# Graph network on one core: expansions twelve pairs ahead, five pairs of edge one-hots, and an earlier look-up

## The chip, the cores and the metric

The kernel runs on one core of a Trainium2 chip. The metric is the device time of one execution in microseconds (us), and the median of several runs is compared. One further execution of each kernel is recorded by the profiler; its rows are the ones shown here. A kernel has five instruction streams: PE (TensorE, matrix multiplications; its weight loads are listed as PEld), DVE (VectorE, elementwise work and reductions), ACT (ScalarE, activation functions), POOL (GpSimd, which here issues the indirect DMAs that gather rows) and SP (SyncE, which here issues the other DMAs). They meet only through semaphores.

## The reference

The input is a graph of 3125 nodes with 256 channels and 103125 directed edges (a loop at each node among them), sorted by their end node. Layer 0 is a graph attention with 8 heads, followed by an MLP; layer 1 is a second attention, normalised over the edges that leave a node. Cut to what matters:

```python
q, k, v = feat @ Wq.T + bq, feat @ Wk.T + bk, feat @ Wv.T + bv      # 8 heads of 32
score = clip(einsum('ehd,ehd->eh', q[dst], k[src]) / sqrt(32), -10, 10)
ex = exp(score - segment_max(score, dst)[dst])
alpha = ex / segment_sum(ex, dst)[dst]
wv = segment_sum(alpha[:, :, None] * v[src], dst)
x = feat + wv @ Wp.T + bp
...
z = leaky_relu(proj_s[src] + proj_t[dst])
e = (z @ W_attn.T)[:, 0]
alpha = exp(e - segment_max(e, src)[src]) / denom[src]
out = segment_sum(feature[src] * alpha[:, None], dst) @ W_fc.T + b_fc
```

Each layer is followed by a layer norm over its input plus its output.

## The kernel before, in words

The edges are cut into tiles of 128, and the tiles into **visits** of G = 30 tiles, which are PAIRS = 15 pairs of tiles. A visit covers edges that end in a window of at most 128 nodes; there are 27 visits. Three passes go over the visits: pass one is the attention of layer 0 (about 120 to 1400 us), then comes the MLP with its norms, pass two computes the scores of layer 1 (about 1710 to 2975 us), and pass three sums its messages (about 2985 us to the end). The change touches passes one and three.

**Pass one.** The engines run the same pairs at different distances from the pair whose messages are summed. For one pair p of visit v:

- POOL gathers the keys and values of the pair's 256 source nodes with two indirect DMAs, one a tile (`gather_pair`, L827). Ahead of them it waits for a free slot, which is the messages of the pair 15 earlier (L832), and for the expansion of the pair LEAD = 5 earlier (L836).
- ACT makes node one-hots, half by half of three pairs: distances (L1225) and their Relu (L1230). PE's `expand` (L957) multiplies them with the visit's rows of q (`visit_rows`) into one of FLIGHT = 5 PSUM banks `px`. The bank is free once the products of the pair five earlier are made (`mul1`). Ahead of p = 0 it waits for the visit's rows, which SP loads, ahead of each third pair for the node one-hots.
- DVE makes products (L1566, which wait for the expansion and the gather), scores (L1572), a clip (L1576) and messages (L1582, which wait for the exponentials). In its step p stand: clip p+3, products p+6, scores p+4, messages p. In steps 1 to 5 a part of the finish of the earlier visit stands ahead of these; the first part, "acc" (L1597), waits until all 15 sums of that visit are done.
- ACT's step p: exponentials p (L1250, which wait for the clip and for the sum of the pair five back), node work, edge distances p+1 (L1237), edge one-hots p-1 (L1244). The edge one-hots lie in a ring of RING = 3 pairs, so L1244 waits for the sum of the pair three back.
- PE's `sum_pair` (L969) multiplies messages and exponentials with the edge one-hots and adds into `pa` (the first EARLY = 8 pairs) or the last bank of `px`.

PE's order is the loop of `visits`: sum p, then expansion p + AHEAD, with AHEAD = 9; the last nine of a visit belong to the next one. The order on every engine is written out by hand.

**Pass three.** DVE's `sums(v)` makes 30 weighted one-hots for the visit (L1983: 16 for pairs 0 to 7, then `late_added`, L2003, then 14 for pairs 8 to 14). Then it prepares the look-up of the next visit: `low_onehots` (L1918, one operation that waits for the row `lo_row`, which SP loads with L739 once the sums of the visit before are done), `high_onehots` (L1925, three), the `output` of the visit before, and `reciprocals` (L1935, L1937), which wait for PE's `look`. PE's loop is `sum_rows` p (L1139), with `look(v + 1)` (L1147, 18 small matmuls) after p == 9. The `found` reciprocals go into the next visit's weights, so the next visit's sums cannot start before them.

Of the kernel before, what the change touches and what calls it, by code (L numbers as in the profile page):

```python
# [8 lines left out]
ACT = mybir.ActivationFunctionType  # L9
# [8 lines left out]
C = 256  # L18
H = 8
# [6 lines left out]
W = -(-N_NODES // P)  # L26
# [9 lines left out]
PAIRS = G // 2  # L36
SLOTS = S // 2
FLIGHT = 5
AHEAD = 9
LEAD = 5  # L40
RING = 3
R = 2 * RING
# [27 lines left out]
def build(nc, io):  # L70

    ctx = ExitStack()
    with ctx:
        def sb(name, shape, dt=F32):
            return ctx.enter_context(nc.sbuf_tensor("sb_" + name, shape, dt))
# [121 lines left out]
        xs = msg[:].rearrange("p j c -> p (j c)")[:, 0:NB * C].rearrange("p (s c) -> p s c", s=NB)  # L197
        hn = sb("hn", [P, NB, C])
        tr = sb("tr", [P, NB, KC, P])
        xt = tr  # L200
        stats0 = prod[:, 2, 0:6 * NB].rearrange("p (s n) -> p s n", s=NB)
        mv0 = prod[:, 2, 6 * NB:8 * NB].rearrange("p (s n) -> p s n", s=NB)
# [218 lines left out]
        def flight(p):  # L421

            return 2 * (p % RING), 2 * (p % RING) + 1

        def places(p):
            return slice(2 * (p % RING), 2 * (p % RING) + 2)
# [482 lines left out]
        def _(pe):  # L909
# [34 lines left out]
            def expand(L, width, parity, v, p):  # L944

                if p == 0:
                    pe.wait_ge(node_in[L], v * 16 + 16)
                if p % RING == 0:
                    pe.wait_ge(hot_t[L], v * HALVES + p // RING + 2)

                if L == 0:
                    pe.wait_ge(mul1, v * PAIRS + p + 1)
                else:
                    pe.wait_ge(slots_free[1], v * PAIRS + p + 1 + PAIRS - RING)
                for i in (0, 1):
                    into = px[:, p % FLIGHT, i * C:i * C + width] if L == 0 else px[:, 2 * (p % RING) + i, 0:width]
                    mm = pe.matmul(into, hots_t[:, 2 * p + i, :], flat(visit_rows[:, bass.ds(parity, 1), 0:width]), start=True, stop=True)  # L957
                mm.then_inc(expd[L], 1)

            def sum_pair(v, p, earlier):  # L960
                pe.wait_ge(hot[0], v * PAIRS + p + 4)
                pe.wait_ge(slots_free[0], v * PAIRS + p + 1 + PAIRS)
                if p == 0:
                    pe.wait_ge(opened, v + 1)
                if p == EARLY and earlier is not None:
                    pe.wait_ge(nd, earlier * ND + NDS["acc"])
                into = pa if p < EARLY else px[:, FLIGHT]
                for i, j in enumerate(flight(p)):
                    mm = pe.matmul(into[:, 0:C + H], onehot[:, j, :], sums_in[:, 2 * (p % FLIGHT) + i, :], start=(p % EARLY == 0 and i == 0), stop=True,  # L969
                                   skip_group_check=True)  # L970
                mm.then_inc(summed, 1)

# [23 lines left out]
            def visits(v, earlier=None, last=False):  # L996

                parity, = value()
                for p in range(PAIRS):
                    if not last and p + AHEAD == PAIRS:  # L1000
                        fetch(v + 1)
                        after, = value()
                    sum_pair(v, p, earlier)
                    if p + AHEAD < PAIRS:
                        expand(0, C, parity, v, p + AHEAD)
                    elif not last:
                        expand(0, C, after, v + 1, p + AHEAD - PAIRS)
                    if earlier is not None and p == 4:
                        sums_carried(earlier)
                    if earlier is not None and p == 6:  # L1010
                        sums_transposed(earlier)
                    if earlier is not None and p == 11:
                        sums_projected(earlier)
# [152 lines left out]
            def sums(v, earlier=None):  # L1166

                for p in range(PAIRS):
                    if p == 0:
                        pe.wait_ge(early_added, v + 1)  # L1170
                    if p == EARLY and earlier is not None:
                        pe.wait_ge(gv, earlier * GV + GVS["agg"])
                    sum_rows(v, p)
                    if earlier is not None and p == 3:
                        out_transposed(earlier)
                        agg_carried(v)
                    if earlier is not None and p == 6:
                        out_projected(earlier)
                    if p == 9:
                        look(v + 1)  # L1180

            pe.wait_ge(ea, 1)
# [10 lines left out]
        def _(act):  # L1193
# [21 lines left out]
            for L in (0, 1):  # L1215
                act.sem_inc(far[L], 1)
                act.sem_inc(hot_t[L], 1)
            act.sem_inc(hot[0], RING)

            def node_distances(L, v, h):  # L1220

# [18 lines left out]
            def edge_onehots(v, p):  # L1240

                act.wait_ge(far_e, v * PAIRS + p + 1)
                act.wait_ge(summed, v * PAIRS + p + 1 + FLIGHT - RING)
                act.activation(onehot[:, places(p), :], away[:, places(p), :], ACT.Relu, bias=1.0, scale=-1.0).then_inc(hot[0], 1)  # L1244

            def exps(v, p):

# [149 lines left out]
        def _(dve):  # L1397
# [571 lines left out]
            def sums(v, earlier=None):  # L1969
                t0 = visit_value(dve, "tile", v)  # L1970
                ex = e_all[:, bass.ds(t0, LOOKED)].rearrange("p (c j) -> p c j", c=THIRDS)
                exs = ex_g[:].rearrange("p (c j) -> p c j", c=THIRDS)
                dve.tensor_scalar(shift_hot[:], iota[:], moved[:, bass.ds(v, 1)], None, ALU.is_equal).then_inc(dgs, 1)
                dve.tensor_scalar(dst_g[:], ndst_f[:, bass.ds(t0, G)], -1.0, n_tab[:, bass.ds(v, 1)], ALU.mult, ALU.subtract).then_inc(dgs, 1)
                dve.tensor_copy(exs[:, 0:2, R:SPAN], ex[:, 0:2, R:SPAN]).then_inc(dgs, 1)
                dve.wait_ge(found_set, v + 1)
                dve.tensor_tensor(exs[:, :, 0:R], ex[:, :, 0:R], found, ALU.mult).then_inc(dgs, 1)
                dve.wait_ge(dgs, v * len(DGS) + len(DGS))

                def weighted(pairs):  # L1980
                    for p in pairs:
                        for j in (2 * p, 2 * p + 1):
                            ins = dve.tensor_scalar(weights[:, j, :], iota_n[:], dst_g[:, j:j + 1], ex_g[:, j:j + 1], ALU.is_equal, ALU.mult)  # L1983
                        ins.then_inc(hot[1], 1)

                weighted(range(EARLY))
                if earlier is not None:
                    late_added(earlier)
                weighted(range(EARLY, PAIRS))
                low_onehots(v + 1)  # L1990
                high_onehots(v + 1)
                if earlier is not None:
                    output(earlier)
                reciprocals(v + 1)

                dve.wait_ge(slots_free[2], v * PAIRS + EARLY + PAIRS)
                dve.tensor_copy(agg[:, 0:C], pa[:, 0:C]).then_inc(early_added, 1)
# [85 lines left out]
```

## Time and profile before

| what | us |
| --- | --- |
| median of 3 runs | 3593.77 |
| lowest and highest | 3590.82, 3594.24 |
| the profiled execution's own time | 3595.89 |
| its span, first to last instruction | 3594.1 |
| busy PE, DVE, POOL, ACT | 2453.4, 2167.2, 2003.5, 1157.3 |

The mean granted clock of TensorE over the span is 0.809 of full speed. Busy time is the time in which an engine executes; waiting for a semaphore, register work and the issue of DMAs by SP are not counted. A row of a timeline gives the start, the duration, engine, line and operation, and in brackets how long the engine stood idle before it and what ended that. "issue" there means that the profile shows nothing that it waited for, "remote" a releaser that the profile could not name.

### The profile page before, as it was taken

The numbers are of one execution on the slowest core, as the hardware profiler recorded it, in microseconds if no ns is written. First come the engines' busy times: TensorE is split into PE (matmuls) and PEld (weight loads), VectorE is DVE, ScalarE is ACT, GpSimd is POOL, SyncE is SP. The second block draws the span as 40 slices with busy tenths as digits, with TensorE's granted clock in tenths as the row PEclk, the third lists the DMA queues.
The fourth block names the chain that finished last, engine by engine and source line by source line (L and its number), as shares of the span: only waits on it lengthen the run. The fifth ranks groups of instructions, "written<-read, shape, count | busy, mean of one in ns | idle before, by whom it ended". The sixth has DMA issues, their size and how long they took to land.

```text
span 3594.1 us, 52711 instructions
## 1 busy us (share of the span) xinstructions
PE 2453.4 (68%) x9841; PEld 1881.5 (52%) x9842; DVE 2167.2 (60%) x6477; ACT 1157.3 (32%) x2751; POOL 2003.5 (56%) x1970
## 2 busy tenths in 40 slices
PE   7577777777777776998455555555555545887787
PEld 3355555566555554785343434444434434766665
DVE  5366666666666667222455555556555556877786
ACT  0355555555555553443212222222222200111111
POOL 0466666666666667001666666666656654555554
PEclk8788898988889887998666666667766666999899
DMA  5666666766666664113777777777777766676675
GB/s 194 197 194 198 195 196 198 199 200 194 197 197 194 198 197 133 44 45 100 213 210 208 213 211 207 214 208 209 209 210 210 211 195 218 218 229 218 215 233 170
DMA packets 358620, 691.82 MB, mean 192 GB/s; under 512 B 77382, under 2 KB 239936, under 8 KB 358571
## 3 DMA queue, kind: packets, MB, share of 16 engines
q0 software_dynamic: 134784, 425.63, 41.6%
q1 hardware_dynamic: 212122, 249.76, 22.2%
q10 hardware_dynamic: 11664, 15.87, 1.3%
q8 instruction: 20, 0.33, 0.0%
q14 instruction: 30, 0.24, 0.0%
HBM read 593.54 MB, written 97.52 MB: 192 GB/s over the span
## 4 chain that ended last, share of the span: by engine, by line
PE 32%; issue 19%; DVE 17%; another core or an unknown queue 14%; ACT 6%; DVEq 4%; ACTq 4%; DMA 1%; SPq 1%; POOL 0%; POOLq 0%
PE ps_px L957 13%; PE ps_px L969 3%; DVE sb_prod L1775 3%; ACT sb_bits L1237 3%; PE ps_pn L1098 3%; PE ps_px L1049 3%; DVE sb_room L1983 2%; PE ps_px L1060 2%; DVE sb_wide L1767 2%; DVEq L386 2%; PE ps_pa L1139 2%; ACTq L1237 2%; ACT sb_onehot L1244 2%; PE ps_px L1076 1%
## 5 line engine op out<-in xcount | busy, mean ns | idle before, releaser
L957 PE MATMUL ps_px<-sb_room 128*128 x3240 | 1092.1, 478 | 428.4 <-DVE sb_low_dots L1768 180.3
L957 PEld LDWEIGHTS ps_px<-sb_room 128*128 128x128 f32 x3240 | 761.1, 244 | 649.3 <-DVE sb_low_dots L1768 207.6
L827 POOL DMA_INDIRECT sb_ring<-proj_rows,sb_idx x324 | 315.4, 973 | 446.6 <-PE ps_px L957 346.0
L1225 ACT ACTIVATE sb_room<-sb_bits,sb_nn_tab 128x768 f32<-128x768 int16 x270 | 250.8, 929 | 896.2 <-PE ps_px L957 647.7
L827 POOL DMA_INDIRECT sb_ring<-kv_rows,sb_idx x324 | 341.8, 1055 | 246.2 <-issue 173.6
L827 POOL DMA_INDIRECT sb_w<-narrow_rows,sb_idx x324 | 309.1, 954 | 173.5 <-issue 83.8
L969 PE MATMUL ps_px<-sb_wide,sb_onehot 128*128 128x264 f32 x756 | 261.5, 478 | 186.0 <-issue 111.8
L969 PE MATMUL ps_pa<-sb_wide,sb_onehot 128*128 128x264 f32 x864 | 272.4, 443 | 148.2 <-ACT sb_onehot L1244 83.4
L1237 ACT ACTIVATE sb_bits<-sb_iota_w,sb_ndst_f 128x128 bf16<-128x128 f32 x810 | 282.3, 390 | 131.5 <-issue 123.2
L1775 DVE SCALAR_TENSOR_TENSOR sb_prod<-sb_wide,ps_pa 128x256 f32<-128x256 f32 x750 | 282.2, 413 | 30.7 <-issue 30.7
L969 PEld LDWEIGHTS ps_px<-sb_wide,sb_onehot 128*128 128x128 f32 x756 | 166.3, 232 | 253.2 <-issue 181.4
L827 POOL DMA_INDIRECT sb_room<-kv_rows,sb_idx x216 | 222.3, 1029 | 117.2 <-issue 56.2
L969 PEld LDWEIGHTS ps_pa<-sb_wide,sb_onehot 128*128 128x128 f32 x864 | 173.4, 213 | 216.6 <-issue 169.0
L1244 ACT ACTIVATE sb_onehot<-sb_bits 128x256 f32<-128x256 bf16 x405 | 164.4, 406 | 379.3 <-remote 280.6
L1572 DVE TENSOR_REDUCE sb_score<-sb_prod 128x16 f32<-128x512 f32 x405 | 273.3, 675 | 0.0
L827 POOL DMA_INDIRECT sb_w<-feat_rows,sb_idx x162 | 164.3, 1014 | 189.5 <-PE ps_px L1139 66.2
L1098 PE MATMUL ps_pn<-sb_room 128*128 128x75 bf16 x810 | 131.2, 311 | 173.4 <-DVE sb_room L1752 72.0
L1139 PE MATMUL ps_pa<-sb_slots,sb_room 128*128 128x256 f32 x540 | 173.3, 474 | 95.0 <-DVE sb_room L1983 52.2
L1983 DVE TENSOR_SCALAR sb_room<-sb_iota_n,sb_dst_g,sb_ex_g 128x128 f32<-128x128 f32 x810 | 217.1, 359 | 18.6 <-issue 17.6
L1230 ACT ACTIVATE sb_room<-sb_room 128x768 f32<-128x768 f32 x270 | 221.1, 828 | 6.4 <-issue 6.3
L1098 PEld LDWEIGHTS ps_pn<-sb_room 128*128 128x128 bf16 x810 | 108.0, 145 | 211.7 <-DVE sb_room L1752 77.2
L827 POOL DMA_INDIRECT sb_slots<-proj_rows,sb_idx x162 | 159.6, 985 | 100.8 <-remote 43.6
(283 smaller groups left out, 4015.0 us busy)
## 6 DMA issues: line engine op xcount, KB each, us to landing
sb_bits<-dst_short SPq DMA_DIRECT2D x280, 192.0 KB
x_edges<-sb_ring SPq DMA_DIRECT2D x54, 768.0 KB
sb_slots<-x_edges SPq DMA_DIRECT2D x54, 768.0 KB
x_edges<-sb_slots SPq DMA_DIRECT2D x27, 768.0 KB
sb_w<-x_edges SPq DMA_DIRECT2D x27, 768.0 KB
sb_msg<-lo_rows SPq DMA_DIRECT2D x28, 576.0 KB
kv_rows<-sb_slots ACTq DMA_DIRECT2D x25, 256.0 KB, 2.3
sb_ring<-kv_rows,sb_idx POOLq DMA_INDIRECT x324
```

The costliest lines, as they stand in the source:

```text
L827: pool.indirect_dma_start(out=out[:, i, :], out_offset=None, in_=rows, in_offset=bass.IndirectOffsetOnAxis(ap=idx[:, 2 * p + i:2 * p + i + ...
L957: mm = pe.matmul(into, hots_t[:, 2 * p + i, :], flat(visit_rows[:, bass.ds(parity, 1), 0:width]), start=True, stop=True)
L969: mm = pe.matmul(into[:, 0:C + H], onehot[:, j, :], sums_in[:, 2 * (p % FLIGHT) + i, :], start=(p % EARLY == 0 and i == 0), stop=True, ski ...
L1098: mm = pe.matmul(pn[:, 0:3 * W], lo_hot[:, :, j], hi_ex[:, :, :, j].rearrange("p a n -> p (a n)"), start=False, stop=True, skip_group_chec ...
L1139: mm = pe.matmul(into, weights[:, 2 * p + i, :], x_slots(p)[:, i, :], start=(i == 0 and p % EARLY == 0), stop=True, skip_group_check=True)
L1225: act.activation(hots_t[:, half(h), :], drow[:, h], ACT.Abs, bias=nn_tab[:, bass.ds(v, 1)]).then_inc(far[L], 1)
L1230: act.activation(hots_t[:, half(h), :], hots_t[:, half(h), :], ACT.Relu, bias=1.0, scale=-1.0).then_inc(hot_t[L], 1)
L1237: ins = act.activation(away[:, j, :], iota_w[:], ACT.Abs, bias=ndst_f[:, bass.ds(t0 + (2 * p + i), 1)])
L1244: act.activation(onehot[:, places(p), :], away[:, places(p), :], ACT.Relu, bias=1.0, scale=-1.0).then_inc(hot[0], 1)
L1572: dve.tensor_reduce(score[:, p % FLIGHT], prod[:, p % 3].rearrange("p (j h d) -> p j h d", j=2, h=H), AX, ALU.add).then_inc(red1, 1)
L1775: ins = dve.scalar_tensor_tensor(out=prod[:, p % 3, i * C:i * C + C], in0=zbuf[:, 2 * (p % FLIGHT) + i, 0:C], scalar=0.0, in1=attn_high, o ...
L1983: ins = dve.tensor_scalar(weights[:, j, :], iota_n[:], dst_g[:, j:j + 1], ex_g[:, j:j + 1], ALU.is_equal, ALU.mult)
```

## The change

- AHEAD goes from 9 to 12, and in PE's loop the expansion of pair p+12 now stands ahead of the sum of pair p.
- The ring of edge one-hots grows from three pairs to five: two more pairs lie in `tr[:, 3]` and `tr[:, 4]`, which the first stage uses for the transposed input. ACT's edge one-hots then wait for the sum five pairs back, and ACT waits once, ahead of pass one, until the first stage has used all of its input (`xt_used`).
- In pass three PE's look-up moves from after pair 9 to after pair 7, and DVE's `low_onehots(v + 1)` moves ahead of the weights of pairs 8 to 14.

```diff
-AHEAD = 9
+AHEAD = 12
...
+        hot_pairs = [onehot[:, 2 * i:2 * i + 2, :] for i in range(RING)] + [tr[:, RING + i] for i in range(FLIGHT - RING)]
...
-                for i, j in enumerate(flight(p)):
-                    mm = pe.matmul(into[:, 0:C + H], onehot[:, j, :], sums_in[:, 2 * (p % FLIGHT) + i, :], start=(p % EARLY == 0 and i == 0), stop=True,
+                for i in (0, 1):
+                    mm = pe.matmul(into[:, 0:C + H], hot_pairs[p % FLIGHT][:, i, :], sums_in[:, 2 * (p % FLIGHT) + i, :], start=(p % EARLY == 0 and i == 0), stop=True,
...
-                    sum_pair(v, p, earlier)
                     if p + AHEAD < PAIRS:
                         expand(0, C, parity, v, p + AHEAD)
                     elif not last:
                         expand(0, C, after, v + 1, p + AHEAD - PAIRS)
+                    sum_pair(v, p, earlier)
...
-                    if p == 9:
+                    if p == EARLY - 1:
                         look(v + 1)
...
             act.sem_inc(hot[0], RING)
+            act.wait_ge(xt_used, W)
...
-                act.wait_ge(summed, v * PAIRS + p + 1 + FLIGHT - RING)
-                act.activation(onehot[:, places(p), :], away[:, places(p), :], ACT.Relu, bias=1.0, scale=-1.0).then_inc(hot[0], 1)
+                act.wait_ge(summed, v * PAIRS + p + 1)
+                act.activation(hot_pairs[p % FLIGHT], away[:, places(p), :], ACT.Relu, bias=1.0, scale=-1.0).then_inc(hot[0], 1)
...
                 weighted(range(EARLY))
                 if earlier is not None:
                     late_added(earlier)
+                low_onehots(v + 1)
                 weighted(range(EARLY, PAIRS))
-                low_onehots(v + 1)
                 high_onehots(v + 1)
```

In the changed kernel line numbers are one higher behind `hot_pairs` and two higher behind ACT's new wait. The order of the instructions at three places follows; a row gives the line, the operation, its tiles and, behind an x, how many stand there one after the other.

PE in pass one, from the start of a visit in the loop, before (`ps_pa` collects sums, `ps_px` holds expansions, `sb_onehot` and `sb_tr` are edge one-hots, `sb_room` node one-hots and rows; ISA and REGISTER_ALU are waits and their numbers):

```order
L962 REGISTER_ALU
L964 REGISTER_ALU
L969 MATMUL ps_pa<-sb_wide,sb_onehot 128x264 x2
L949 ISA
L952 REGISTER_ALU
L957 ISA
L957 MATMUL ps_px<-sb_room 128x256 x2
```

The same place after the change:

```order
L953 ISA
L958 ISA
L958 MATMUL ps_px<-sb_room 128x256 x2
L962 REGISTER_ALU
L963 REGISTER_ALU
L965 REGISTER_ALU
L970 MATMUL ps_pa<-sb_wide,sb_onehot 128x264 x2
```

The visit's first sum, with its waits (L962 to L965), now stands behind the wait of the expansion of pair 12 for products (L953).

DVE in pass three, from the first 16 weights of a visit, before (`sb_room` takes the weights, `sb_bits` the one-hots of the look-up, `sb_msg` holds the low rows):

```order
L1983 TENSOR_SCALAR sb_room<-sb_iota_n,sb_dst_g,sb_ex_g 128x128 x16
L2002 ISA
L2003 TENSOR_TENSOR sb_agg<-sb_agg,ps_px 128x256
L1983 TENSOR_SCALAR sb_room<-sb_iota_n,sb_dst_g,sb_ex_g 128x128 x14
L1917 ISA
L1918 TENSOR_SCALAR sb_bits<-sb_msg,sb_hn 128x2304
```

And after the change:

```order
L1985 TENSOR_SCALAR sb_room<-sb_iota_n,sb_dst_g,sb_ex_g 128x128 x16
L2004 ISA
L2005 TENSOR_TENSOR sb_agg<-sb_agg,ps_px 128x256
L1919 ISA
L1920 TENSOR_SCALAR sb_bits<-sb_msg,sb_hn 128x2304
L1985 TENSOR_SCALAR sb_room<-sb_iota_n,sb_dst_g,sb_ex_g 128x128 x14
```

The low one-hots and their wait for the low rows (L1919) now have the 14 weights behind them.

PE in pass three, the middle of a visit, before (pair by pair; `sb_hn,sb_bits` is the look-up):

```order
L1139 MATMUL ps_pa<-sb_slots,sb_room 128x256 x2
L1132 REGISTER_ALU
L1139 MATMUL ps_px<-sb_slots,sb_room 128x256 x2
L1132 REGISTER_ALU
L1139 MATMUL ps_px<-sb_xwm,sb_room 128x256 x2
L1144 REGISTER_ALU
L1147 MATMUL ps_px<-sb_hn,sb_bits 128x75 x18
```

And after the change:

```order
L1140 MATMUL ps_pa<-sb_slots,sb_room 128x256 x2
L1145 REGISTER_ALU
L1148 MATMUL ps_px<-sb_hn,sb_bits 128x75 x18
L1133 REGISTER_ALU
L1140 MATMUL ps_px<-sb_slots,sb_room 128x256 x2
```

The 18 matmuls of the look-up and their wait (L1145) now stand ahead of pairs 8 and 9.

## Rows read from the trace of the kernel before

**Rows 1.** Busy us of each engine by stage, passes one and three, granted clock, DMA.
```profile
150.00:1350.00 1200.00, 894.73 (x3295) 696.64 (x3296) 777.78 (x1724) 648.91 (x1871) 801.43 (x775) 0.87 0.68 196
3050.00:3550.00 500.00, 404.54 (x2008) 335.56 (x2009) 389.80 (x1131) 76.01 (x94) 272.71 (x277) 0.92 0.68 221
```

The columns of rows 1 are the stretch, its length, the busy time of PE, PEld, DVE, ACT and POOL with the number of instructions, TensorE's granted clock, the busy share of the DMA engines and GB/s.

**Rows 2.** Groups of instructions on POOL, 150 to 1350 us: busy, mean ns | idle before.
```profile
L827 POOL DMA_INDIRECT sb_ring<-kv_rows,sb_idx x312 | 330.3, 1059 | 146.7 <-issue 74.4 <-PE ps_px L957 42.8 <-remote 23.0
L827 POOL DMA_INDIRECT sb_room<-kv_rows,sb_idx x203 | 209.1, 1030 | 111.6 <-issue 52.5 <-PE ps_px L957 38.0 <-remote 18.3
L827 POOL DMA_INDIRECT sb_slots<-kv_rows,sb_idx x156 | 162.2, 1040 | 50.0 <-issue 47.3 <-PE ps_px L957 2.4 <-DVE sb_wide L1582 0.3
L827 POOL DMA_INDIRECT sb_xwm<-kv_rows,sb_idx x104 | 99.8, 960 | 90.5 <-remote 59.9 <-issue 24.8 <-PE ps_px L957 5.4
```

**Rows 3.** Timeline of POOL; from 717.80 to 730.33 there are ten gathers.
```profile
714.54 0.95 POOL L827 DMA_INDIRECT sb_xwm<-kv_rows,sb_idx  x1 [0.30 <-issue]
717.80 0.94 POOL L827 DMA_INDIRECT sb_xwm<-kv_rows,sb_idx  x1 [2.32 <-remote]
...
730.33 0.94 POOL L827 DMA_INDIRECT sb_ring<-kv_rows,sb_idx  x1 [0.30 <-issue]
733.27 0.94 POOL L827 DMA_INDIRECT sb_ring<-kv_rows,sb_idx  x1 [2.00 <-PE ps_px L957]
```

**Rows 4.** Timeline of PE, the two expansions ahead of that train.
```profile
710.70 1.03 PE L957 MATMUL ps_px<-sb_room 128*128 x4
...
714.12 1.03 PE L957 MATMUL ps_px<-sb_room 128*128 x4
```

**Rows 5.** Timelines of DVE and of ACT at the same moment.
```profile
717.05 0.69 DVE L1566 TENSOR_TENSOR sb_prod<-ps_px,sb_room 128x512 f32<-128x512 f32 x1 [3.82 <-remote]
...
717.04 0.42 ACT L1244 ACTIVATE sb_onehot<-sb_bits 128x256 f32<-128x256 bf16 x1 [4.69 <-remote]
```

**Rows 6.** Waits, 400 to 1200 us: us in total, times, longest.
```profile
ACT sb_onehot L1244 <- remote: 192.0, 41, 7.6
DVE sb_prod L1566 <- PE ps_px L957: 167.3, 65, 4.7
```

**Rows 7.** Timeline of DVE in pass three, pieces of four visits.
```profile
3073.52 3.73 DVE L1983 TENSOR_SCALAR sb_room<-sb_iota_n,sb_dst_g,sb_ex_g 128x128 f32<-128x128 f32 x14
...
3085.39 1.57 DVE L1935 TENSOR_TENSOR ps_px<-ps_px,sb_bits 128x1350 f32<-128x1350 f32 x1 [2.60 <-remote]
...
3118.84 0.87 DVE L1918 TENSOR_SCALAR sb_bits<-sb_msg,sb_hn 128x2304 bf16<-128x2304 bf16 x1 [0.35 <-DMA sb_msg<-lo_rows]
...
3239.10 3.16 DVE L1983 TENSOR_SCALAR sb_room<-sb_iota_n,sb_dst_g,sb_ex_g 128x128 f32<-128x128 f32 x11
...
3245.49 0.82 DVE L1918 TENSOR_SCALAR sb_bits<-sb_msg,sb_hn 128x2304 bf16<-128x2304 bf16 x1 [1.26 <-DMA sb_msg<-lo_rows]
...
3255.52 1.57 DVE L1935 TENSOR_TENSOR ps_px<-ps_px,sb_bits 128x1350 f32<-128x1350 f32 x1 [2.35 <-remote]
```

**Rows 8.** Timeline of SP's queue, three issues of the low rows.
```profile
3069.35 0.38 SPq L739 DMA_DIRECT2D sb_msg<-lo_rows  x1
...
3112.10 0.38 SPq L739 DMA_DIRECT2D sb_msg<-lo_rows  x1
...
3242.45 0.69 SPq L739 DMA_DIRECT2D sb_msg<-lo_rows  x1
```

**Rows 9.** Timeline of PE in pass three, pair 9 of a visit and the look-up.
```profile
3081.04 1.03 PE L1139 MATMUL ps_px<-sb_xwm,sb_room 128*128 128x256 f32 x4
3081.90 0.78 PE L1147 MATMUL ps_px<-sb_hn,sb_bits 128*128 128x75 bf16 x18
```

**Rows 10.** Timelines of PE and ACT ahead of pass one.
```profile
104.35 1.03 PE L921 MATMUL ps_px<-sb_wqkv,sb_tr 128*128 128x256 f32 x4
...
117.53 0.94 ACT L1225 ACTIVATE sb_room<-sb_bits,sb_nn_tab 128x768 f32<-128x768 int16 x1 [2.80 <-DVEq L1554]
```

**Rows 11.** Timeline of POOL, the gather that meets the low one-hots of 3118.84.
```profile
3118.15 0.98 POOL L827 DMA_INDIRECT sb_xwm<-feat_rows,sb_idx  x1 [0.30 <-issue]
```

## The prediction, made before the changed kernel ran

> **What bounds the kernel now.** I read the busy time by stage first. In pass one no engine is full: POOL works 801 of 1200 us, PE 895, DVE 778 [rows 1]. So waiting sets the pace, and the next view is POOL's groups of gathers. Its idle time before 775 gathers adds up to 146.7 + 111.6 + 50.0 + 90.5 = 398.8 us, and part of that is the fixed 0.30 us between two gathers: 775 x 0.30 = 232.5 us. The other 166.3 us are pauses [rows 2]. The timeline shows their beat: ten gathers (five pairs) run from 717.80 on, then POOL pauses, and the next train starts 15.47 us after this one [rows 3]. With ten gathers in a train the 775 make 77.5 trains, so a pause costs 166.3 / 77.5 = 2.15 us beyond the 0.30. The whole pass has 405 pairs, 81 trains, 174 us of pauses.
>
> What ends a pause stands in three timelines. PE's expansions start at 710.70 and 714.12 and last 1.03 us [rows 4]. Yet DVE, which has used up the expansions that it has seen, goes on with its products (L1566) only at 717.05, and ACT, waiting for a sum in L1244, at 717.04, the same moment to 0.01 us [rows 5]; POOL, which waits on expansions too, follows at 717.80 [rows 3]. So PE's signals arrive late and in one go, after POOL's last gather of the train before, which ran from 714.54 to 715.49. Over 800 us ACT waits 192.0 us before L1244 and DVE 167.3 us for expansions [rows 6]. One such arrival is a **flush** below: POOL stops because it sees no news, and the news comes once it stops. The gain to be had is fewer flushes.
>
> In pass three DVE (390 of 500 us) and PE (405) are both near full [rows 1], and the chain through DVE decides: sums of the visit, then the reciprocals of the next (L1935), which wait for the look-up that PE makes late.
>
> **The change, part by part.**
>
> *Edge one-hots, five pairs.* Say that at a flush the sums up to s are seen. Before, one-hots are made up to s+3 (ring of three), and PE cannot sum past them; that is three pairs. Five pairs pass in a cycle, so two more get through by signals that arrive during the train. After the change one-hots wait for the sum five pairs back, and so do the exponentials (they did before). ACT then stops at the exponentials of s+6, ahead of the one-hots s+5 in its order, so one-hots reach s+4: four pairs. With the same two more, six pairs a cycle.
>
> *Expansions twelve ahead.* Alone, the wider ring would stop at DVE: products reach only the expansions seen at the flush, before s+9, one step short of what s+4 wants. With twelve ahead they reach past it. No instruction is added or removed; the 405 expansions and sums stay.
>
> Sum of both: 405 / 6 = 67.5 trains in place of 81, 13.5 pauses less, 13.5 x 2.15 = **-29 us**. Bounds: no pause left, -174 us; one more in each of 27 visits, 27 x 2.15 = +58 us. I take -29, which the count of the rings gives.
>
> *Expansion ahead of the sum on PE.* Now sum p stands behind expansion p+12, which needs the products p+7. Within a visit DVE is there by then. At a visit's start it isn't free: products 7 stand in DVE's step 1 behind the closing addition (L1597), which needs the last sum of the visit before to be seen. So one flush or early signal must fall between sum 14 and sum 0 in each visit. Nothing if a flush is due there anyway; up to one pause, 2.15 us, a visit if not. I take 0 and keep +58.
>
> *Next visit's first expansion at step 3, not 6.* It asks for the visit's rows and node one-hots three pairs sooner, 3 x 15.47 / 5 = 9.3 us. ACT makes those one-hots in its step 4, where it makes the edge one-hots that sum 3 needs too, so PE waits for step 4 either way: 0. SP's load of the rows is a visit ahead.
>
> *ACT's new wait at the start, for the first stage's input.* The last matmul that reads it ends at 104.35 + 1.03 = 105.4 us and ACT's first one-hots start at 117.53 [rows 10]: covered by 12 us, cost 0.
>
> *Pass three: look-up after pair 7, low one-hots ahead of weights 8 to 14.* The look-up leaves two pairs sooner, and pairs are 0.86 us apart on PE [rows 9]: 1.7 us. But low one-hots need the low rows, which SP orders only after the last sum of the visit before. In the visit from 3069 on, SP issues them at 3069.35 [rows 8], and the new place, where weights 8 begin, is at 3073.52 [rows 7]. From issue to use the trace shows 3.04 us (3242.45 to 3245.49) and 6.74 us (3112.10 to 3118.84), both times ended by that transfer [rows 7, 8]. So DVE waits there between nothing and 3069.35 + 6.74 - 3073.52 = 2.57 us, with 14 weights, the high one-hots and the output behind it. The reciprocals idled 2.60 us in this visit [rows 7], which the sooner look-up removes: the visit changes by -2.60 to -0.03 us. In the visit of 3239 the place comes at 3239.10, the data at 3245.49: a wait of 6.39 in place of 1.26, +5.13, less the 2.35 idle before its reciprocals, +2.78 [rows 7]. Over 26 visits these are -68 and +72 us. I take **0**: undisturbed visits lie near -0.03 with the longer landing, some gain, and the late ones lose about what they gain.
>
> The first row on a rule that speaks against the move: the gather at 3118.15 runs into low one-hots that begin at 3118.84, and takes 0.98 us, 0.03 more than the 0.95 of others [rows 3, 7, 11]. Low one-hots now come 3.73 us sooner, the time of 14 weights [rows 7], and so meet other gathers; by the row that is 26 x 0.03 = 1 us. The Trainium skill, "SBUF — State Buffer", in the box on the "DVE blocks DMA" trap under "SBUF: two separate sides", says that a VectorE operation in a two-port mode keeps GpSimd from writing descriptors until it ends. By that rule a gather could be held for the operation's whole 0.82 us a visit, and the sum would get worse by up to 26 x 0.82 = 21 us, if PE waits for that gather.
>
> **Sum.** -29 + 0 on the profiled execution's 3595.9 us gives 3566.9. That execution lies 2.1 us above the median of the three runs, 3593.8, so the forecast on the median's scale is 3593.8 - 29 = **3565 us**.
>
> **The rivals.**
> 1. *Whole cycles.* The visit's end needs a flush of its own. 15 pairs in cycles of at most six are 6 + 6 + 3: three pauses a visit, as now. Then nothing is won: 3594. For it: trains are five pairs today, exactly a third of a visit. Against: signals that slip through in a train may clear the end without a pause. 0.18.
> 2. *Two cycles a visit.* If the seen expansions carry DVE further than I count, seven or eight pairs pass: 54 trains, -58 us, 3536. Against: the exponentials' wait on the sum five back is untouched. 0.12.
> 3. *Slower: the closing addition puts PE in line.* If sum 14's signal falls into the silent part of a train, expansion 12, sum 0, ACT's one-hots and DVE's messages all stand still, POOL runs out of room and pauses a fourth time. In every second visit that is 13.5 x 2.15 = +29, 3623; in each, +58, 3652. It decides from the point where the early signals no longer cover the end of a visit: then the pauses per visit exceed three. For it: sum 0 was free of this before. 0.17.
> 4. *Slower: low rows land late.* If most visits of pass three look like that of 3239, +72 and -29 make +43, 3637; half of them, about 3600. 0.05 for a net loss.
> 5. *Slower: held gathers.* A gather that meets the low one-hots lasts out their 0.82 us [rows 7] in each of 26 visits, 21 us, and the gain in pass one is missing as well: 3594 + 21 = 3615. The gather of 0.98 us speaks against it [rows 11]. 0.03. (The rule of the Trainium skill's SBUF page, above, is this mechanism.)
>
> **How the numbers follow.** My forecast, six pairs a cycle, has 0.45; its own range is 3536 to 3594 with the uncertain pass three. With rival 2 faster gets 0.57, rival 1 gives the same 0.18, rivals 3 to 5 slower 0.25. "Same" means within 0.2%, 7.2 us, about what a measurement of this kernel can tell from no change. The range reaches from 3526, below rival 2, to 3624, the half case of rival 3; each visit with a fourth pause lies outside.
>
> **What would show it.** In the profile after: trains of twelve gathers or more where there were ten, 2.5 pauses a visit and POOL's idle time shorter by about a sixth; a smaller wait of ACT's edge one-hots; and no PE gap ahead of the expansion at a visit's start. Trains of ten or fewer would mean rival 1, or 3 if pauses number over three a visit. In pass three the idle before the reciprocals should go and a new idle appear ahead of the low one-hots; the second longer than the first is rival 4. The forecast is wrong if PE's signals come at other times than POOL's pauses once the order on PE is changed, since then the count of pauses prices nothing.

## The result and the profile after

The changed kernel is slower: median 3618.33 us (3600.74 to 3634.12, 10 runs) against 3593.85 us (3585.33 to 3597.90, 10 runs). The ratio is 1.0067, interval 1.0045 to 1.0089, or +24 us. I forecast 3565 us with 0.57 on faster.

The profiled execution of the changed kernel took 3634.16 us, at the upper end of its runs, 38 us more than that of before. From PE's first expansion to the last sum pass one took 1310.3 us against 1283.2 (+27.1); pass two, which the change leaves alone, 1276.3 against 1272.6; pass three from its first to its last sum 600.3 against 593.1. The end of pass one shows in the last gather (POOL) and the last sum (PE). Before:

```profile
1368.61 0.95 POOL L827 DMA_INDIRECT sb_xwm<-kv_rows,sb_idx  x1 [0.30 <-issue]
...
1401.41 2.13 PE L969 MATMUL ps_px<-sb_wide,sb_onehot 128*128 128x264 f32 x4 [1.16 <-DVE sb_wide L1582]
```

And after:

```profile
1382.34 0.95 POOL L828 DMA_INDIRECT sb_xwm<-kv_rows,sb_idx  x1 [0.30 <-issue]
...
1428.77 2.13 PE L970 MATMUL ps_px<-sb_wide,sb_tr 128*128 128x264 f32 x4 [1.17 <-DVE sb_wide L1584]
```

The last gather ends 13.7 us later (1383.3 against 1369.6). From there to the last sum it takes 47.6 us, before 34.0: the other half. POOL's groups of gathers, 150 to 1350 us, which answer to [rows 2]:

```profile
L828 POOL DMA_INDIRECT sb_ring<-kv_rows,sb_idx x310 | 315.0, 1016 | 185.4 <-issue 84.3 <-DVE sb_wide L1584 40.9 <-remote 34.6
L828 POOL DMA_INDIRECT sb_room<-kv_rows,sb_idx x204 | 198.5, 973 | 114.1 <-remote 55.4 <-issue 53.4 <-PE ps_px L958 5.3
L828 POOL DMA_INDIRECT sb_slots<-kv_rows,sb_idx x150 | 148.1, 987 | 65.0 <-issue 43.8 <-PE ps_px L958 14.3 <-remote 6.9
L828 POOL DMA_INDIRECT sb_xwm<-kv_rows,sb_idx x104 | 103.2, 992 | 71.7 <-remote 32.2 <-issue 26.7 <-PE ps_px L958 12.5
```

The idle time is 436.2 us for 768 gathers; less 0.30 each, 205.8 us are pauses, where there were 166.3. Counted over the whole pass with pauses above 0.6 us, 106 trains stand against 86. Before, 72 of them had ten gathers; now 26 have ten, 25 eight, 14 twelve to sixteen, and most of the others two or four. But a gather costs less: 764.8 / 768 = 0.996 us against 801.4 / 775 = 1.034. Shorter gathers pay back most of the longer pauses, not all: 768 gathers in 1200 us against 775 are 0.9% fewer, 11 us over the 810 gathers of the pass.

What is new among the pauses is the wait for a free slot, which the messages of the pair 15 earlier end. POOL's waits for messages before `sb_ring`, 150 to 1350 us (us in total, times, longest), before and after:

```profile
POOL sb_ring L827 <- DVE sb_wide L1582: 6.4, 21, 0.3
...
POOL sb_ring L828 <- DVE sb_wide L1584: 40.9, 23, 5.9
```

Before, none of these was longer than the 0.3 us between any two gathers. Now POOL runs through its slots and stands for up to 5.9 us, in all about as much as the pauses grew (39.5 us).

What waits, 400 to 1200 us, answers to [rows 6]:

```profile
DVE sb_wide L1584 <- ACT sb_wide L1252: 132.1, 31, 11.5
PEld ps_px L970 <- issue: 97.2, 35, 8.6
PEld ps_px L958 <- issue: 96.2, 59, 10.3
ACT sb_wide L1252 <- remote: 86.4, 21, 9.6
...
PE ps_px L958 <- DVE sb_prod L1568: 62.7, 10, 10.7
```

The 192.0 us of ACT's one-hots and the 167.3 us of DVE's products are gone. In their place messages wait for exponentials (132.1), exponentials for sums (86.4) and, new, expansions for products (62.7). A visit's start shows the last. PE first, then DVE:

```profile
866.15 2.12 PE L970 MATMUL ps_px<-sb_wide,sb_tr 128*128 128x264 f32 x4 [3.77 <-ACT sb_tr L1246]
869.77 2.07 PE L958 MATMUL ps_px<-sb_room 128*128 x4 [1.51 <-issue]
871.64 1.97 PE L970 MATMUL ps_pa<-sb_wide,sb_onehot 128*128 128x264 f32 x4
...
868.31 0.43 DVE L1599 TENSOR_TENSOR sb_agg<-sb_agg,ps_px 128x264 f32<-128x264 f32 x1 [3.50 <-issue]
```

Sum 14 ends at 868.27, the closing addition follows at 868.31, products 7 after it, expansion 12 starts at 869.77 and the next visit's first sum at 871.64. PE stood 1.5 us, DVE 3.5. This is the queue that rival 3 described.

In pass three the waits changed places, 3050 to 3550 us, before and after:

```profile
L1935 DVE TENSOR_TENSOR ps_px<-ps_px,sb_bits 128x1350 f32<-128x1350 f32 x23 | 36.1, 1571 | 50.9 <-remote 43.5 <-issue 4.9 <-PE ps_px L1147 2.5
...
L1918 DVE TENSOR_SCALAR sb_bits<-sb_msg,sb_hn 128x2304 bf16<-128x2304 bf16 x23 | 19.0, 826 | 10.0 <-issue 8.3 <-DMA sb_msg<-lo_rows 1.6
```

```profile
L1937 DVE TENSOR_TENSOR ps_px<-ps_px,sb_bits 128x1350 f32<-128x1350 f32 x23 | 36.0, 1565 | 20.9 <-remote 20.9
...
L1920 DVE TENSOR_SCALAR sb_bits<-sb_msg,sb_hn 128x2304 bf16<-128x2304 bf16 x23 | 19.2, 836 | 79.4 <-issue 45.3 <-DMA sb_msg<-lo_rows 34.2
```

Ahead of the reciprocals DVE idled 50.9 us in that stretch before and now 20.9; ahead of the low one-hots 10.0 and now 79.4.

### The profile page after: what moved, and what is told of

It reads as the page before. It is cut to its first block, busy times and chain, and to the rows that moved or that the text cites. A ratio compares the mean times of both kernels' runs of the same rounds, so it can differ in the third digit from the quotient of the medians.

```text
span 3632.3 us, 52761 instructions
## 1 busy us (share of the span) xinstructions
PE 2431.8 (67%) x9841; PEld 1869.4 (51%) x9842; DVE 2165.0 (60%) x6477; ACT 1162.7 (32%) x2751; POOL 1976.4 (54%) x1970
## 3 DMA queue, kind: packets, MB, share of 16 engines
q0 software_dynamic: 134784, 425.63, 40.9%
## 4 chain that ended last, share of the span: by engine, by line
PE 34%; issue 20%; another core or an unknown queue 14%; DVE 13%; ACT 7%; DVEq 5%; ACTq 5%; DMA 2%; SPq 2%; POOL 0%; POOLq 0%
PE ps_px L958 14%; PE ps_pa L970 3%; ACT sb_bits L1239 3%; DVE sb_prod L1777 3%; PE ps_pn L1099 3%; PE ps_px L1050 3%; PE ps_px L1061 2%; DVEq L387 2%; PE ps_px L1140 2%; DVE sb_wide L1769 2%; PE ps_pa L1140 2%; PE ps_px L970 1%; PE ps_px L1077 1%; DVE sb_room L1985 1%
## 5 line engine op out<-in xcount | busy, mean ns | idle before, releaser
L958 PEld LDWEIGHTS ps_px<-sb_room 128*128 128x128 f32 x3240 | 743.6, 242 | 870.3 <-issue 389.4
L828 POOL DMA_INDIRECT sb_ring<-kv_rows,sb_idx x324 | 328.5, 1014 | 287.7 <-issue 183.9
L828 POOL DMA_INDIRECT sb_room<-kv_rows,sb_idx x216 | 210.4, 974 | 121.7 <-remote 58.6
L970 PE MATMUL ps_pa<-sb_wide,sb_onehot 128*128 128x264 f32 x648 | 200.5, 438 | 42.2 <-ACT sb_onehot L1246 23.3
L970 PE MATMUL ps_px<-sb_wide,sb_tr 128*128 128x264 f32 x432 | 144.5, 466 | 114.3 <-ACT sb_tr L1246 84.0
L1769 DVE TENSOR_TENSOR sb_wide<-ps_px,sb_w 128x512 f32<-128x512 f32 x162 | 111.2, 686 | 176.2 <-PE ps_px L958 101.4
L1140 PE MATMUL ps_pa<-sb_slots,sb_room 128*128 128x256 f32 x540 | 157.6, 439 | 66.4 <-issue 33.7
L828 POOL DMA_INDIRECT sb_slots<-kv_rows,sb_idx x162 | 160.0, 988 | 68.7 <-issue 47.5
L828 POOL DMA_INDIRECT sb_xwm<-feat_rows,sb_idx x162 | 159.7, 986 | 66.8 <-issue 45.1
## 6 DMA issues: line engine op xcount, KB each, us to landing
sb_bits<-dst_short SPq DMA_DIRECT2D x280, 192.0 KB
```

Source lines behind the costliest of these rows:

```text
L828: pool.indirect_dma_start(out=out[:, i, :], out_offset=None, in_=rows, in_offset=bass.IndirectOffsetOnAxis(ap=idx[:, 2 * p + i:2 * p + i + ...
L970: mm = pe.matmul(into[:, 0:C + H], hot_pairs[p % FLIGHT][:, i, :], sums_in[:, 2 * (p % FLIGHT) + i, :], start=(p % EARLY == 0 and i == 0), ...
L1140: mm = pe.matmul(into, weights[:, 2 * p + i, :], x_slots(p)[:, i, :], start=(i == 0 and p % EARLY == 0), stop=True, skip_group_check=True)
L1769: dve.tensor_tensor(zbuf[:, pair(p), 0:C], px[:, places(p), 0:C], proj_slots(p)[:, :, 0:C], ALU.add)
```

## The experiments

Times are ratios to the kernel before on the same chip. These kernels share a chip: e1 to e4 (3590.80 us before), e5 to e8 (3551.68), e9 to e12 (3546.63), e13 to e16 (3592.30), e17 and e18 (3556.05). One us is about 0.0003. A time in us behind a ratio is the ratio's, on that chip's time before.

**Which part pays: e1 to e4.** e1 is the changed kernel with pass three put back:

```diff
-                    if p == EARLY - 1:
+                    if p == 9:
                         look(v + 1)
...
-                low_onehots(v + 1)
                 weighted(range(EARLY, PAIRS))
+                low_onehots(v + 1)
```

> The changed kernel with its pass three put back (look-up after pair 9, low one-hots behind all weights). Theory A (pass one pays, because expansion 12 waits for the closing addition at each visit's start): most of the 24 us stay, about +17, 3611. Theory C (pass three pays, because low one-hots wait for low rows): at most +8, 3602 or less. A gain of 20 us or more would bring back my forecast for pass one.

Measured 1.0073 (1.0052 to 1.0095), +26 us: pass one pays all of it. e2 is the reverse, that edit alone in the kernel before.

> The kernel before with the edit of pass three alone. Theory A: about +7, 3601, as pass three was 7 us longer in the profiled execution. Theory C: +16 to +24, 3610 to 3618. My prediction's term was 0.

Measured 0.9970 (0.9954 to 0.9987), -11 us. The profiled executions' +7 in pass three misled both theories: by itself the edit gains. The two parts alone add up to +15 us; the whole change measured +24, with 16 to 32 inside its interval.

e3 adds only the ring to the kernel before:

```diff
+                act.wait_ge(summed, v * PAIRS + p + 1)
+                act.activation(hot_pairs[p % FLIGHT], away[:, places(p), :], ACT.Relu, bias=1.0, scale=-1.0).then_inc(hot[0], 1)
...
+                    mm = pe.matmul(into[:, 0:C + H], hot_pairs[p % FLIGHT][:, i, :], sums_in[:, 2 * (p % FLIGHT) + i, :], start=(p % EARLY == 0 and i == 0), stop=True,
```

> The kernel before with the ring of five pairs of edge one-hots and ACT's waits alone; expansions nine ahead and behind the sum, pass three as before. Count of the rings: products reach the expansions seen, s+9, so DVE stops at step s+3 as before: 0 to -10, 3584 to 3594. If ACT's late exponentials (theory B: one-hots five ahead let ACT and POOL run into a stop that is ended later) are the cost, +10 or more here too. A gain of 20 us or more would mean that the ring was the limit and the expansions were not.

Measured 1.0000 (0.9986 to 1.0014): nothing, as the count said. e4 is e1 with the finish three steps later:

```diff
-                    if earlier is not None and 1 <= p <= len(FINISH):
-                        finish(earlier, FINISH[p - 1])
+                    if earlier is not None and 4 <= p <= len(FINISH) + 3:
+                        finish(earlier, FINISH[p - 4])
...
-                    if earlier is not None and p == 4:
+                    if earlier is not None and p == 6:
                         sums_carried(earlier)
```

> Pass one as changed (pass three as before), but DVE's finish of the earlier visit stands in steps 4 to 8 and not 1 to 5, and PE's carry, transposition and projection after pairs 6, 9 and 12 and not 4, 6 and 11. Theory A: expansion 12 no longer waits for sum 14; pass one falls to the old time or below it, 3565 to 3594. Theory B (the run-ahead itself costs, wherever the finish stands): stays within 8 us of the kernel with pass one alone, about 3611.

Measured 1.0057 (1.0033 to 1.0082). Against e1 that is 6 us less, within the intervals: the closing addition, theory A, isn't the main cost. Something in the run-ahead is, theory B.

**What in the run-ahead: e6 to e8, all on e4.** e6 changes what POOL waits for in pass one:

```diff
-                pool.wait_ge(expd[L], v * PAIRS + p + 1 + PAIRS - LEAD)
+                pool.wait_ge(expd[L], v * PAIRS + p + 1 + PAIRS - (LEAD if L else 2))
```

> The kernel with the closing addition three steps later, and POOL waits in pass one for the expansion two pairs back, not five, so that its gathers run some 12 pairs ahead of the sums and not 15. Theory B1 (POOL's longer run-ahead gives more time in which ACT and PE's signals are slow): the steady rate returns to the old 46.3 us a visit or below, about 3600. Theory B2 (the run-ahead is harmless, a stop elsewhere sets the rate): 3614 as before this edit, or slower by shorter trains and more pauses.

Measured 0.9996 (0.9978 to 1.0013): the 20 us of e4 are gone. e7 puts `sum_pair` ahead of `expand` again.

> The kernel with the closing addition three steps later, and PE takes the sum ahead of the expansion again, still twelve ahead. The first sum of the pass started 11 us later in that kernel, since expansion 12 stands ahead of it; with the sum first one of these pairs is gone: 3 to 6 us less, 3608 to 3611. If the order of PE were the main cost, most of the 20 us come back, 3594 to 3600.

Measured 1.0055 (1.0035 to 1.0075): the order on PE does nothing that can be told. e8 takes `act.wait_ge(summed, v * PAIRS + p + 1)` out of the edge one-hots.

> The kernel with the closing addition three steps later, and ACT's edge one-hots no longer wait for the sum five pairs back, which the exponentials of the same pair have already waited for a step before on the same engine. In the later part of a train ACT's wait instructions take 0.7 us each. Theory D (that is what bounds the pairs of a cycle, not the ring): 405 waits fewer, some half of them slow, give 5 to 20 us, 3594 to 3609. If the wait for sums itself bounds, no change: 3614.

Measured 1.0057 (1.0039 to 1.0075), the ratio of e4: no gain shows, though the intervals would hide the low end of theory D's 5 to 20 us.

**The lag by itself: e9 to e12.** By the waits alone (AHEAD plus LEAD) POOL may gather 9 + 5 = 14 pairs beyond the sums in the kernel before and 12 + 5 = 17 in the changed one, where the 15 slots can stop it first. e6 brings it back to 14. e9 and e10 set 17 and 12 with all else as before: they are the kernel before with one number, `PAIRS - (LEAD if L else 8)` and `PAIRS - (LEAD if L else 3)` in POOL's wait.

> The kernel before, with one number changed: in pass one POOL waits for the expansion eight pairs back, not five, so its gathers may run as far ahead of the sums (some 14 pairs) as in the changed kernel. Theory B1 (POOL's run-ahead is the cost): slower by 10 to 25 us, though PE, ACT and DVE stay as before. Theory B2 (the far expansions or PE's order cost): no change within 5 us.

> The kernel before, with POOL waiting for the expansion three pairs back in pass one. Theory B1 taken further: less run-ahead, 0 to -15 us. If five pairs back is already where POOL runs short of room to start its next train, longer pauses: +10 us or more.

Measured 1.0034 (1.0019 to 1.0048) and 0.9964 (0.9951 to 0.9976): +12 and -13 us from a number that changes no work. The busy time of sums and gathers in the first 1000 us, with their counts (PE and PEld of the line of the sum, then POOL of the line of the gather), e9:

```profile
0.00:1000.00 1000.00, 356.83 (x1104) 229.31 (x1104) 0.87 0.67 199
...
0.00:1000.00 1000.00, 586.77 (x580) 0.87 0.67 199
```

And e10:

```profile
0.00:1000.00 1000.00, 365.43 (x1120) 234.14 (x1120) 0.87 0.68 199
...
0.00:1000.00 1000.00, 584.81 (x580) 0.87 0.68 199
```

A sum has four records, a pair two gathers. Both kernels have gathered 290 pairs; e9 has summed 276, e10 280. In these two executions the last gather ends at 1353.2 and 1351.4, the last sum at 1403.1 and 1366.9 (single executions differ more than the medians do: e13 below, with e10's number, has 24.8 us from the last gather to the last sum where e10 has 15.4):

```profile
1352.26 0.95 POOL L827 DMA_INDIRECT sb_xwm<-kv_rows,sb_idx  x1 [0.30 <-issue]
...
1401.08 2.05 PE L969 MATMUL ps_px<-sb_wide,sb_onehot 128*128 128x264 f32 x8 [1.74 <-DVE sb_wide L1582]
```

```profile
1350.12 1.31 POOL L827 DMA_INDIRECT sb_xwm<-kv_rows,sb_idx  x1 [0.30 <-issue]
...
1364.04 2.83 PE L969 MATMUL ps_px<-sb_wide,sb_onehot 128*128 128x264 f32 x12
```

Between these two the gathers keep their pace; the sums trail them by more or fewer pairs, and that lag stands behind the last gather. e11 is e1 with e6's wait, the closing addition in its early place.

> Pass one as changed (pass three as before), with POOL waiting for the expansion two pairs back; the closing addition stands in step 1 as in the changed kernel. Theory B1: most of the loss of pass one (26 us by its ratio) goes without moving the closing addition, what stays, 4 to 10 us, is the price of expansion 12 waiting for it. Theory A (the closing addition is the main cost): 20 us or more stay.

Measured 1.0008 (0.9991 to 1.0026): of e1's 26 us, 23 go with the one number. e12 has the expansions without the ring: e1 with three pairs of one-hots.

> Expansions twelve ahead and ahead of the sum, with the ring of edge one-hots at three pairs and pass three as before. Theory B1: the run-ahead of POOL comes from the expansions alone, so the whole loss of pass one is here, +20 to +30 us. If the ring of five gave something back that the loss hid, this is slower still, +40 or more.

Measured 1.0055 (1.0038 to 1.0073), +20 us: the expansions carry the loss, and the ring neither adds nor takes away what can be told.

Here the lag is not the whole price. In the changed kernel half of the loss stands ahead of the last gather's end, and in e12's execution more than that: its last gather ends at 1364.7, where e9's, e10's and e11's end at 1353.2, 1351.4 and 1345.1, and the last sum follows 37.6 us later, in e11 40.3. What is new ahead of these gathers are pauses for slots. The row of POOL's waits for messages again, e11 and then e12:

```profile
POOL sb_ring L828 <- DVE sb_wide L1584: 3.0, 10, 0.3
...
POOL sb_ring L828 <- DVE sb_wide L1583: 34.4, 18, 5.6
```

With POOL held two pairs back (e11, and e6 too) there is no such wait over 0.3 us. So the lead costs in two ways, by the sums left over at the end and by POOL running out of slots on the way; how they share the loss differs from kernel to kernel (e7, without a loss in the gathers, has 52.1 us from the last gather to the last sum).

**The wait for low rows, and a better kernel: e5, e13, e14, e15.** e5 is e2 with SP's load moved ahead of the third stream, with a register of its own for the visit after next:

```diff
+                fetch_low(v + 2)
+                later, = value_low()
                 for c in range(THIRDS):
+                    if c == 2:
+                        sp.wait_ge(low_hot, v + 2)
+                        sp.sem_inc(sp_seen, 1)
+                        low_rows(later)
```

> The kernel before with the edit of pass three alone, and SP issues the low rows of the visit after next ahead of its third stream instead of after it, as soon as the low one-hots have freed the row. If the new wait of low one-hots costs time there, pass three falls further: about 8 us below the kernel with the edit alone, 3574 against 3582. If the wait is hidden (DVE has slack before the next sums), no change beyond 4 us. My prediction priced that wait at 0 to 2.6 us a visit against the gain of the sooner look-up.

Measured 0.9901 (0.9876 to 0.9926), -35 us, where e2 had -11. Its groups, 2990 to 3490 us:

```profile
L1937 DVE TENSOR_TENSOR ps_px<-ps_px,sb_bits 128x1350 f32<-128x1350 f32 x25 | 39.1, 1566 | 14.0 <-remote 12.8 <-PE ps_px L1149 1.2
L1920 DVE TENSOR_SCALAR sb_bits<-sb_msg,sb_hn 128x2304 bf16<-128x2304 bf16 x25 | 20.8, 833 | 7.6 <-DMA sb_msg<-lo_rows 7.5
```

Both idle times are small now, 14.0 and 7.6 us for 25 visits. The remaining three (e13: e5 with e10's number; e14: the kernel before with 2 in that place; e15: the changed kernel with 2 and with e5's load):

> The kernel before with the edit of pass three, low rows issued early, and POOL waiting for the expansion three pairs back in pass one. If both gains are independent: the ratios multiply, 0.9901 x 0.9964 = 0.9865, about 48 us below the kernel before. If the shorter lag only moved waiting elsewhere: 0.990.

> The kernel before, POOL waiting for the expansion two pairs back in pass one. Theory L (the lag of sums behind gathers is the price, some 3 to 6 us a pair): another 3 to 6 us below three pairs back, ratio about 0.995. If POOL now runs out of room while signals are seen, the steady pace breaks and it is slower than three pairs back.

> The changed kernel, all its parts, with POOL waiting for the expansion two pairs back in pass one and low rows issued early in pass three. Theory L and the results so far: pass one as before or 3 us longer (1.0008), pass three 35 us shorter (0.9901): ratio about 0.991. If the expansions and the ring still cost in the steady pace: above 0.995.

Measured 0.9891 (0.9867 to 0.9914), 0.9970 (0.9954 to 0.9985) and 0.9930 (0.9902 to 0.9957). e13 is 39 us faster than the kernel before, but not clearly faster than e5; independent gains, 0.9865, lie just outside its interval. Two pairs back shows no gain over three. The changed kernel, rid of both waits, is 25 us faster than before and no faster than e5, which lacks its pass one.

**What sets the pace of pass one: e16 to e18.** e16 gathers half rows from the same table (`kv_rows` seen as rows of 256) and reads that half for products and messages alike; e17 issues one gather a pair and reads it for both tiles:

```diff
-                for i in (0, 1):
+                for i in (0, 1) if L else (0,):
                     pool.indirect_dma_start(
```

> The kernel before with gathers of 1 KB rows in place of 2 KB in pass one: keys and values are read from one half row each, so the numbers that come out are not the layer's; the instructions on every engine are the same. Theory F (the bytes of the gathers make the signals late and set the pace): pass one shortens by 50 us or more, trains have no pauses or the waits of ACT's one-hots shrink to a half or less. Theory G (POOL's issuing of gathers does it, whatever the bytes): pause and pace as before, within 20 us.

> The kernel before with one gather a pair in place of two in pass one: the second tile of each pair uses the rows of the first, so the numbers that come out are not the layer's; PE's and ACT's instructions are the same, DVE's too but for the address that they read. Theory G (POOL's issuing of gathers sets the pace and makes the signals late): a pair takes 2.0 to 2.6 us in place of 3.1, pass one shortens by 200 to 400 us. If another engine or wait sets the pace: within 60 us of the kernel before.

> The same leaving out of each pair's second gather, in the kernel with the changed pass one and the closing addition three steps later. If the wider ring and the far expansions were held back by POOL's issuing alone, this is faster than the other kernel with half the gathers by 10 us or more; if they buy nothing in any case, the two are equal within 10 us or this one is slower.

e16: 1.0011 (0.9992 to 1.0031), while the traffic of 150 to 1350 us fell from 196 to 111 GB/s and ACT's one-hots waited 194.4 us where [rows 6] have 192.0; theory F falls. e17 (two executions, as e18): 0.8782 (0.8740 to 0.8825), -433 us; e18: 0.8795 (0.8759 to 0.8831). The busy time of e17, columns as in [rows 1]:

```profile
150.00:950.00 800.00, 773.10 (x3350) 610.16 (x3350) 796.98 (x1759) 654.11 (x1912) 405.70 (x396) 0.99 0.61 172
```

With half the gather instructions pass one takes 843.5 us (1283.2 in the kernel before, on another chip); DVE is busy 797 of 800 us and POOL 406. So two gathers a pair on POOL, with the late signals that come with them, set the pace of pass one, not their bytes; whether the instructions count or the rows that they fetch, which are halved too, was not separated. The changed pass one buys nothing there either (e18 against e17), but with DVE full a longer look-ahead had nothing to gain.

## Why the prediction was wrong

- **"Six pairs a cycle", 67.5 trains, -29 us: the step that failed.** Trains did not get longer: 106 stand where 67.5 were forecast (86 before, by the same count, where I took 81), and pauses grew by 39.5 us in 1200. The term measured 0 for the ring alone (1.0000, e3) and +20 us for the expansions alone (1.0055, e12). Two more pairs getting through in a train, which I carried over from before, was an assumption, and my count of what stops a train left out POOL's 15 slots. With the expansions five pairs back seen sooner, POOL runs until the slots are full and waits for messages (40.9 us, up to 5.9 at a time).
- **What bounds pass one.** I read that no engine is full and that flushes end the waits. The first is true, the flushes are there. The price of 2.15 us for each was not borne out as a sum: of the 39.5 us that the pauses grew, some 29 came back as shorter gathers (0.038 us each, 768 of them). No run had clearly fewer trains at the same work, so what a flush saved would bring stays untested. e17 shows that the pace hangs on the number of gathers.
- **A cost without a term.** The expansions three further ahead let POOL lead the sums by more. [Rows 4] and [rows 5] had the parts of it: POOL waits on expansions that it sees, five back. I priced the waits within a cycle and not the distance between the engines at the two ends of the pass. Held back, the loss goes (e11, 23 of 26 us; e6); given to the kernel before, a loss appears (e9).
- **Rival 3.** Its sign and its size are nearest (3623 for the half case; measured 3618), its queue stands in the trace, and POOL does run out of room. Its sign of more than three pauses a visit tells little: 106 / 27 = 3.9, but 86 / 27 = 3.2 before. As the cause the closing addition isn't borne out: moving it changes 6 us that the intervals don't separate (e4 against e1), and 4 us once POOL is held (e6 against e11). That its number came close is luck in part.
- **Pass three, 0.** By itself -11 us (e2), inside my ends of -68 and +72, and my 0 lies outside its interval. The two terms were as described: the look-up's idle went, and the wait for low rows came. What that wait costs shows in e5 against e2, 0.7%, some 24 us or about 1 us a visit, on the side of the longer landing.
- **Held gathers, rival 5.** My row of 0.98 us was too kind. In e5, which has the low one-hots in their early place, 37 gathers meet them and take 1.14 us on average, the longest 1.77; the 263 that meet neither low nor high one-hots take 0.96. One of them, DVE first:

```profile
3158.48 0.81 DVE L1920 TENSOR_SCALAR sb_bits<-sb_msg,sb_hn 128x2304 bf16<-128x2304 bf16 x1
...
3158.65 1.45 POOL L829 DMA_INDIRECT sb_xwm<-feat_rows,sb_idx  x1 [0.30 <-issue]
```

By these means the hold cost some 37 x 0.18 = 7 us of POOL's time in e5 (an estimate), against the rival's 21, and e5 gains 35 us all the same. The rule of the Trainium skill ("SBUF — State Buffer", the box on the "DVE blocks DMA" trap under "SBUF: two separate sides") would have GpSimd wait out the operation; the trace agrees in the direction, with gathers longer by 0.18 us on average and not by the 0.81 us of the operation.

- **The wait at the start, the first expansions of the next visit.** e3 has the first wait and no loss. The second was not tried by itself.

Why the signals come late while POOL issues gathers stays open. Bytes don't do it (e16), and halving the gathers ends it (e17); the path between was not tried. Why gathers got shorter when the pauses grew stays open too.

## What to carry to other kernels

When no engine is full, ask first what the pace would be with half of one engine's instructions, since a pause that looks like pure loss can be paid back elsewhere in part. A deeper look-ahead on one engine deepens the lead of every engine that waits on it. Where the producer sets the pace, the longer lead gained nothing here in the middle of the pass, ran the producer out of slots and left more sums for the end, so bound the lead where the pace is made. When an operation moves ahead, move the load that it waits for as well: the load was worth more here than the move.

## What the runs showed of the hardware

- Halving the bytes of indirect gathers (196 to 111 GB/s) left their pace unchanged (1.0011), while halving their number took 433 us off.
- With all gathers, ACT's semaphore instructions took about 0.7 us each in the later part of many trains (58 of 819 between 150 and 930 us in the kernel before) and 0.02 us for the most part elsewhere; in e17 none took over 0.04 us.
- Gathers in pass three got longer where they met certain operations of DVE. In e5 the 37 that met the low one-hots took 1.14 us, the 24 that met the high one-hots 1.68, the 263 others 0.96. That these operations are the cause was not tested by itself.
- With half the gathers TensorE's granted clock was 0.99 in pass one, against 0.87 before [rows 1], with PE busy 97% of that stretch instead of 75%.
